# Attention and a mixture of experts on one core: probability-value products in pairs, two experts' weights loaded later

### What does this kernel compute?

```python
x = hidden                                  # 1024 tokens x 256, 16 heads of 16
h = layernorm(x); q, k, v = h @ Wq.T, h @ Wk.T, h @ Wv.T; rope on q, k
mem = (elu(q)+1) @ ((elu(k)+1).T @ v) / denom
attn = softmax(q @ k.T / 4) @ v             # every head, 1024 x 1024 scores
x = x + (sigmoid(gate) * mem + (1 - sigmoid(gate)) * attn) @ Wo.T
h = layernorm(x)
# 8 experts, top 2 of them for a token, F = 688
x = x + sum_k weight_k * ((silu(h @ gate_w[e].T) * (h @ up_w[e].T)) @ down_w[e].T)
```

### What does the change do?

Products of two groups are issued together every eighth step, so the probabilities take 16 buffers. The second eight lie where the gate and up weights of experts 5 to 7 go, so experts 5 and 6 are loaded once the last product is done (expert 7 was loaded behind attention already), each with a semaphore of its own.

```diff
--- before.py
+++ after.py
@@ -123,6 +123,8 @@
         qst = words(A + 8192, 4, 4, HALF, dt=BF16)
         max_ones = mem[SROWS:SROWS + 2, A:A + 2 * NQ * T]
         prob = words(A + 12288, 8, HALF)
+        LATE_GU = (5, 6, 7)
+        prob_odd = words(G + LATE_GU[0] * HB * 2 * F, 8, HALF)
         resid = words(A + 12288, 2, HB, HALF)
         tmp_odd = words(A + 14336, 4, HALF)
 
@@ -255,6 +257,7 @@
         more_again = sem("more_again")
         sum_init, scattered = sem("sum_init"), [sem("scattered0"), sem("scattered1")]
         gu_in, dn_in = sem("gu_in"), sem("dn_in")
+        gu_late = [sem(f"gu_late{e}") for e in range(3)]
         xg_in = [sem("xg_in0"), sem("xg_in1")]
         xgT_ps, xgT_ready, gu_ps, silu_ready, hid_ready = (sem(n) for n in
             ("xgT_ps", "xgT_ready", "gu_ps", "silu_ready", "hid_ready"))
@@ -295,6 +298,10 @@
             return (4, 6, 5, 4, 6, 7, 6, 6)[idx] if hf else 7
 
         TAIL = ALL - LEAD + 4
+
+        def prob_at(t):
+            return (prob, prob_odd)[t // 8 % 2][:, t % 8]
+
         LAST = STEPS * (UNITS - 1)
         FIRST_X = ALL - 14
 
@@ -362,10 +369,6 @@
         def adds(t):
 
             return sum(K if shared(n) else 1 for n in range(t + 1))
-
-        def needs(t):
-
-            return E if any(E - 1 in experts(n) for n in range(t + 1)) else E - 1
 
         def place(i, t):
 
@@ -556,9 +559,9 @@
                     pool.wait_ge(av_ps, 4 * (e - e % 2) + 2 * (e % 2) + m + 1)
                     if m == 0:
                         fill(e * T, (e + 1) * T)
-                    elif e < E - 1:
+                    elif e < LATE_GU[0]:
                         pool.dma_start(gu[:, e], gu_d[:, e]).then_inc(gu_in, 16)
-                    else:
+                    elif e == E - 1:
                         fill(E * T, NSLOT)
                 if e in (2, 4, 6):
                     u = e // 2 + 1
@@ -614,10 +617,13 @@
             load_down((0, 1, 2, 4))
             pool.wait_ge(sct_ps, ALL)
             load_down((3, 5))
+            pool.wait_ge(av_ps, 8 * UNITS)
+            for e in LATE_GU[:2]:
+                pool.dma_start(gu[:, e], gu_d[:, e]).then_inc(gu_late[e - LATE_GU[0]], 16)
             reciprocal_root(slice(4, 8), 6)
             second_exp(1)
             pool.wait_ge(lg_ps, 2)
-            pool.dma_start(gu[:, E - 1], gu_d[:, E - 1]).then_inc(gu_in, 16)
+            pool.dma_start(gu[:, E - 1], gu_d[:, E - 1]).then_inc(gu_late[2], 16)
             scatter(1)
             pool.wait_ge(sum_init, 48)
             for t in range(NT):
@@ -695,10 +701,10 @@
             def steps(i, t):
 
                 u, r, n = place(i, t)
-                if t % 4 == 0 and t >= 8:
-                    act.wait_ge(av_ps, 16 * i + t // 4 - 1)
+                if t % 4 == 0 and t >= 12:
+                    act.wait_ge(av_ps, 16 * i + max(t // 4 - 3, 1))
                 act.wait_ge(sct_ps, n + 1)
-                nc.scalar.activation(prob[:, t % 8], psum[:, score_bank(n, t)], ACT.Exp,
+                nc.scalar.activation(prob_at(t), psum[:, score_bank(n, t)], ACT.Exp,
                                      scale=HD ** -0.5).then_inc(exp_ready, 1)
                 if r == 3 and t > 3:
                     osb_copy(u - 1, (t // STEPS - 1) % 2)
@@ -1236,7 +1242,7 @@
                         pe.wait_ge(osb_ready, u)
                     pe.wait_ge(v_staged, u + 1)
                 for j in range(4):
-                    ins = mm(psum[32 * j:32 * j + 32, 6], vst[:, g // 8 % 2, kb, j], prob[:, (4 * g + j) % 8],
+                    ins = mm(psum[32 * j:32 * j + 32, 6], vst[:, g // 8 % 2, kb, j], prob_at(4 * g + j),
                              start=(kb == 0), stop=(kb == 7), skip_group_check=True)
                 ins.then_inc(av_ps, 1)
 
@@ -1348,7 +1354,8 @@
                     score(i, t + LEAD)
                 if t == 4:
                     pe.wait_ge(lin_ready, 5)
-                if t > 1 and t % 4 == (3 if isinstance(n, int) and n >= TAIL else 1):
+                if t > 8 and t % 8 == (3 if isinstance(n, int) and n >= TAIL else 1):
+                    product(i, t // 4 - 2)
                     product(i, t // 4 - 1)
                 if r == TURN and t > TURN:
                     turn_o(u - 1, (t // STEPS - 1) % 2, last_in_seven(n, t) + 1)
@@ -1371,7 +1378,10 @@
             def gate_up(t, chunks=range(4)):
                 if 0 in chunks:
                     pe.wait_ge(xgT_ready, t + 1)
-                    pe.wait_ge(gu_in, 16 * needs(t))
+                    pe.wait_ge(gu_in, 16 * LATE_GU[0])
+                    for e in experts(t):
+                        if e in LATE_GU:
+                            pe.wait_ge(gu_late[e - LATE_GU[0]], 16)
                 if t and 2 in chunks:
                     pe.wait_ge(hid_ready, t)
                 elif t:
@@ -1418,6 +1428,7 @@
                 products(t % 2, experts(t)).then_inc(y_ps, 1)
 
             attention(pe, steps)
+            product(NQ // 2, NQ * STEPS // 4 - 2)
             pe.wait_ge(exp_ready, ALL - 3)
             gate_up(0, (0,))
             product(NQ // 2, NQ * STEPS // 4 - 1)
```

### Where does the old version spend its time?

One profiled execution on the slowest core, in us unless ns is written; L12 is line 12 of the kernel. 1 busy time (PEld: TensorE's weight loads), 2 busy tenths in 40 slices (PEclk: granted clock), 3 DMA queues, 4 the chain that ended last, 5 costly groups with the idle time before them and its releaser, 6 DMA issues.

```text
span 463.4 us, 6469 instructions
## 1 busy us (share of the span) xinstructions
PE 404.6 (87%) x2144; PEld 202.9 (44%) x2145; DVE 275.1 (59%) x521; ACT 191.7 (41%) x335; POOL 102.2 (22%) x94
## 2 busy tenths in 40 slices
PE   0993395599899999999999999989999999999991
PEld 0552063322222223234242223457776567777761
DVE  6478599778587887877979931166433323233320
ACT  1225440167577676765756689521111111111110
POOL 6055340020020203000100620003641232212112
PEclk9998579699899999999999999999999999999996
DMA  6224856249293958200000239423431132221232
GB/s 201 94 91 105 178 103 114 92 135 296 92 282 127 300 156 262 70 23 1 1 0 2 78 83 342 156 84 112 136 47 31 32 45 47 32 37 24 23 103 23
DMA packets 24265, 48.15 MB, mean 104 GB/s; under 512 B 4304, under 2 KB 17744, under 8 KB 22384
## 3 DMA queue, kind: packets, MB, share of 16 engines
q0 software_dynamic: 7824, 30.27, 23.6%
q1 hardware_dynamic: 15840, 15.96, 13.6%
q10 hardware_dynamic: 576, 1.58, 1.1%
HBM read 30.05 MB, written 18.74 MB: 105 GB/s over the span
## 4 chain that ended last, share of the span: by engine, by line
PE 68%; DVE 10%; DMA 8%; SPq 5%; issue 3%; ACT 2%; POOL 1%; DVEq 0%; POOLq 0%; ACTq 0%
PE psum L1133 62%; DVE mem L834 4%; DMA mem<-parts_d 3%; PE psum L1396 3%; DMA parts_d<-mem 2%; SPq L404 2%; SPq L399 2%; DMA mem<-mem 2%; DMA mem<-x 1%; ACT mem L701 1%; SPq L412 1%; PE psum L1385 1%; PE psum L1255 1%; DVE mem L807 1%; DVE mem L810 1%
## 5 line engine op out<-in xcount | busy, mean ns | idle before, releaser
L1133 PE MATMUL psum<-mem 128*32 128x512 f32 (+12 forms) x1904 | 380.6, 460 | 36.1 <-DMA mem<-parts_d 15.2
L1133 PEld LDWEIGHTS psum<-mem 128*32 128x32 f32 (+6 forms) x1904 | 173.7, 134 | 221.4 <-issue 97.5
L701 ACT ACTIVATE mem<-psum 128x512 f32<-128x512 f32 x256 | 137.9, 602 | 87.5 <-PE psum L1133 85.3
L834 DVE TENSOR_REDUCE mem<-psum 128x1 f32<-128x1024 f32 x128 | 152.3, 1218 | 35.9 <-PE psum L1133 34.7
L715 ACT ACTIVATE mem<-psum 128x688 f32<-128x688 f32 x18 | 13.4, 746 | 84.4 <-PE psum L1133 84.4
L596 POOL DMA_INDIRECT sum_d<-mem x18 | 28.1, 1559 | 84.9 <-ACT mem L719 59.4
L1019 DVE COPY mem<-mem 128x3 f32<-128x3 f32 x18 | 3.4, 187 | 56.3 <-PE psum L1385 56.3
L1031 DVE COPY mem<-psum 128x512 f32<-128x512 f32 x18 | 12.4, 691 | 30.9 <-PE psum L1396 30.9
L550 POOL DMA_DIRECT2D xg_d<-mem x9 | 8.1, 898 | 87.4 <-PE psum L1133 87.4
L719 ACT ACTIVATE mem<-psum,mem 128x256 f32<-128x256 f32 x18 | 8.6, 476 | 42.9 <-PE psum L1133 42.9
L1023 DVE TENSOR_TENSOR mem<-mem,psum 128x688 f32<-128x688 f32 x18 | 15.7, 870 | 4.8 <-ACT mem L715 4.1
(11 more groups left out here) (119 smaller groups left out, 193.0 us busy)
## 6 DMA issues: line engine op xcount, KB each, us to landing
mem<-gate_up POOLq DMA_DIRECT2D x8, 1376.0 KB, 8.2
xg_d<-mem POOLq DMA_DIRECT2D x8, 1036.0 KB, 7.6
mem<-down POOLq DMA_DIRECT2D x4, 1024.0 KB, 7.8
parts_d<-mem SPq DMA_DIRECT2D x12, 256.0 KB, 2.7
mem<-parts_d SPq DMA_DIRECT2D x24, 128.0 KB, 4.1
mem<-parts_d SPq DMA_DIRECT2D x48, 64.0 KB, 2.2
mem<-xg_d SPq DMA_DIRECT2D x16, 129.5 KB, 2.1
mem<-down POOLq DMA_DIRECT2D x2, 704.0 KB, 11.1
```

What stands on the lines that cost most here:

```text
L701: nc.scalar.activation(prob[:, t % 8], psum[:, score_bank(n, t)], ACT.Exp, scale=HD ** -0.5).then_inc(exp_ready, 1)
L834: V.tensor_reduce(mx[:, par, k:k + 1], banks(2 * (k % 2), 2), AX.X, ALU.max).then_inc(max_ready, 1)
L1133: return nc.tensor.matmul(*a, **k)
```

### How long did it take before?

| | |
|---|---|
| median of 3 runs | 467.46 us (465.14 to 469.33) |
| profiled execution: its own time, its span | 465.48 us, 463.4 us |
| busy: PE, DVE, ACT, POOL | 404.6, 275.1, 191.7, 102.2 us |
| granted clock, 90 to 130 us and 130 to 340 us | 0.90, 1.00 |
| 190 to 240 us (attention): PE, DVE, ACT busy | 47.91, 40.71, 32.50 of 50 us |
| 340 to 400 us (experts): PE busy | 60.00 of 60 us |
| chain that ended last: PE, DVE, DMA | 68%, 10%, 8% |

### What happened to the run time?

Slower: a run takes 4.2% more time than it did.

The changed kernel takes 486.9 us in the median of 10 runs (485.81 to 489.15), the kernel before 467.35 us on the same chip; the ratio is 1.0424, with a 95% interval of 1.0396 to 1.0452. It is slower, as forecast, but by about 20 us instead of 9, and outside the range of 464 to 485 us.

The account below looks back on a forecast made before the run. TensorE was taken to set the pace, with VectorE close behind. 467.5 us plus 8 (rounds), plus 2 (mixing), minus 1 (last 44 steps) gave about 476 us; range 464 to 485 us, held 8 times in 10.

Parts of the forecast that it names:

- The pairs leave VectorE's scores bunched: Attention rounds: four score pairs in a row meet two buffers, so the fourth pair waits for VectorE's second reduction.
- the rounds: Some 26 eight-step rounds of attention that still carry scores for VectorE: about 0.3 us lost in each, +8 us.
- the mixing: Four short VectorE operations per finished unit delay that round's first reduction: about +0.4 us for each of six units, +2 us.
- the term of the round: Eight steps in attention: two groups end at 5.95 or 6.05 us against 5.68, about 0.3 us lost.
- The second group of products: Second group of a pair on TensorE: estimated at 0.85 us, where a group alone costs 1.00 us.
- ScalarE has spare time: ScalarE's exponentials in attention, 602 ns each and overlapped, were said to have spare time.
- 26 rounds: Eight-step rounds still carrying scores for VectorE, each charged about 0.3 us: +8 us.
- The last 44 steps: End of attention, where no scores for VectorE are left: pairing saves perhaps 1 us.
- The later loads of two experts: Expert loads moved later were to land long before their tiles: no cost.
- What the pairs were to save: Halved switches between full matmuls and 32-column products on TensorE: eight steps from 5.68 us to about 5.5.

### Why was the prediction right in its direction and short by half?

The change costs about 20 us, and two causes of nearly the same size make them.

- **The pairs leave VectorE's scores bunched: 12.0 us.** This was foreseen, at 9 us net (8 for the rounds, 2 for the mixing, 1 back at the end). The scores that VectorE reduces have two places; between two pairs of product groups TensorE asks for four pairs of scores in a row and then for none for 1.86 us. With the products alone put in pairs and the loads started when they used to, the kernel takes 478.15 us, with single groups and all else of the change 466.15 us. In a clean round of eight steps TensorE's weight loads pause 0.70 us ahead of the third pair of scores and 0.42 us ahead of the fourth, and the round is 6.22 us against 5.68. With reductions of 0.69 us in place of 1.22 (half of the keys left out, in both kernels) the round is 5.51 us, and the excess of a quiet unit (one with no other work on TensorE and no wait for a transfer) falls from 2.4 to 0.7 us.
- **The step in it that was too small** is the term of the round: forecast at 0.3 us more for eight steps, measured at 0.5 in the clean round and 0.4 to 0.85 in the others of a quiet unit, 2.4 us in all. In the clean round the first reduction started 1.08 us behind the first weights, as forecast, but TensorE was back at 3.57 us where the forecast had the second reduction's end, 3.43, and the last matmuls ended at 184.38 - 180.02 = 4.36 us, not at 4.1. The second group of products was right: estimated at 0.85 us, measured at 0.86. What else VectorE does was counted for the mixing alone; in the round where it splits and turns the maxima the loss is 6.94 - 6.09 = 0.85 us.
- **"ScalarE has spare time"** holds for its sum, not for its order. During the products it idles 1.80 us at a stretch, and the round that ends at step 9 is 6.67 us in place of 6.27, whatever the reductions take. With short reductions TensorE idles 0.77 us in that round until an exponential frees a place for its scores, just after ScalarE has copied the finished unit's sums. That giving up one of the three places in rotation around those steps plays a part is argued and was not tried.
- **Luck in the 9 us:** the forecast charged 26 rounds alike. Against single groups, with old load times, the unit behind the quiet one loses only 0.8 us and the next 1.1, where it charged 1.6 us for each, so the sum lands nearer to 12.0 than its rounds do.
- **The last 44 steps** were forecast to gain 1 us and lost about 1 us: at the store that is issued behind the last unit's maxima the paired kernel with the old load times is 11.4 us behind the one with single groups (285.74 against 274.32 us), at the end 12.6.
- **The later loads of two experts cost nothing**, as forecast: with them and single groups the kernel takes 466.15 us, ratio 0.9997.
- **The loads that stayed in attention were not looked at: 9.3 us.** The sum has a term for the two loads that were moved and none for the others. This is the step that put the result outside the range. GpSimd starts the fills of 1036 KB (rows written to the buffer from which the experts' tiles are read) and the loads of 1376 KB (their weights) on counts of products. With pairs the first products come four steps later and a fill and a load go out together; the fills come 2 us nearer to the issue of the next unit's maxima, and the last 2.4 MB are issued 3.6 and 2.7 us ahead of it. TensorE waits 4.39 us for the maxima at the end of unit 0 (before 1.68) and 2.06 us at the end of unit 1 (before, none). With nothing but the fills held back to the loads, and products in single groups, the kernel takes 475.48 us against 466.15, and waits 4.60 us there. The Trainium skill, "DMA: Bandwidth & Descriptors", section "Queues, rings and completion order", says that an engine for transfers takes turns between the queues that have work, a packet at a time. By that a small transfer would overtake a large one's remainder; here it did so hardly at all, since the maxima issued at 109.92 us were there at 121.4 us, just after the second load (107.3 + 13.2 = 120.5 us). Of the eight kernels measured seven wait there, and in each of them TensorE went on 0.3 to 1.0 us after the second load had landed.
- **The clock made some of the waits dearer.** After the wait of 4.39 us, in which TensorE did nothing, the granted clock was 0.57 and 0.75 in the next two stretches of 5 us, that is at the 1.2 GHz level for much of them, and the products that took 1.86 us took 3.57. In the kernel before, whose wait there is 1.68 us, it was 0.83 and 0.82. With the loads started at their old times it was 1.00. The Trainium skill, "TensorE: Matmul & The Clock Gate", section "What's actually happening", has 1.2 GHz for an idle TensorE and 2.4 GHz for a busy one. The drop behind these waits agrees. The length of a wait alone does not tell it, though: behind one of 2.84 us (single groups, bunched loads, end of unit 1) the clock stayed at 1.00, and behind one of 2.06 us it fell to 0.68.
- **What the pairs were to save** is real and small. One group takes 1.00 us from its first weights to the next full ones, two take 1.86 us: 0.14 us in eight steps. The Trainium skill, "TensorEngine Tiling (Array Packing)", section "Key Properties", says that a change of the tiling mode drains TensorE. The trace has a gap of 0.84 us between the last product weights and the next full ones after every group, but most of it must be the group's own work: with one such gap fewer in eight steps only 0.14 us went.

The part of the pairs and the part of the loads, 12.0 and 9.3 us, add to 21.3 us, beside 20.8 us measured against the kernel with single groups. Open stays what the 0.3 us are, of the 0.7 that a quiet unit still loses with short reductions, that do not stand in the round with ScalarE's wait, and why the transfers themselves took longer in one kernel than in another with the same triggers.

### What carries over to other kernels?

When work is put together on the engine that sets the pace, list each engine that it feeds and count the places between them: a long stretch that feeds nothing needs as many filled places as the others empty in it, and two places with work of 1.2 us are gone in a stretch of 1.9. Then look for everything that counts that work as a clock, transfers above all; a fill moved 2 us nearer to a small transfer that the engine needs can hold that transfer up. A trigger of its own for such loads gave back 8.7 us here, but with shorter reductions a wait of 4.29 us stayed, so look at the trace again.

### What did the runs show that was not expected?

- A transfer of 8 KB in all that follows 2.4 MB took 11.5 us from its issue to the matmul that it released (109.92 to 121.42 us); in the kernel before it was 8.6 us (108.56 to 117.15).
- Short reductions, which free VectorE of over 50 us (689 ns in place of 1218, 105 times in attention), moved the kernel before by 2 us.
- A kernel that is faster in unit 0's rounds can gain nothing from it: with pairs, short reductions and old load times TensorE was early at the end of the unit, waited 4.29 us for the same transfer, and fell to the lower clock (0.50 in the next 5 us).
- Waits of 1.68 and 2.06 us were followed by the lower clock, and others of 2.60 us (before, with short reductions) and 2.84 us were not: the clock there stayed at 1.00.
